# Keeping the broadcast s2 row in PSUM, and transposing through two banks, in a graph-attention and experts kernel

## What was changed

The row `s2_rows` becomes a PSUM tensor of four banks. TensorE writes it there once, already scaled by SLOPE through `c2_wide`, and the z pass reads it there; the four evictions on ScalarE and their semaphore go. The other four banks serve the rest of the attention: the transposes of a tile take turns in two of them (`q % 2`), the products in the other two, the values in all four and, for the last four tiles of values, in the two of the products. So the transposes of quarters 2 and 3 wait until quarters 0 and 1 of the same tile have been rounded and their remainders taken, and those of quarters 0 and 1 until quarters 2 and 3 of the tile before have. Before the loop, all eight early transposes come ahead of the s2 products, and the values of the last four tiles ahead of quarters 2 and 3 of the first tile's transposes; the Exp table of ScalarE is loaded right after the first square root.

```diff
         v_full = at("v_full", LOW + 26 * K, [P, T - SPLIT_T, DX])
-        s2_rows = at("s2_rows", LOW + 32 * K, [P, N])
         adj_sb = at("adj_sb", LOW + 40 * K, [P, 2, N])
...
 
-        bank = [ctx.enter_context(nc.psum_tensor(f"bank{i}", [P, BANK], F32)) for i in range(8)]
-        turn_bank, attn_bank, wide_bank, value_bank = bank[0:4], bank[4:6], bank[6:8], bank[4:8]
-        early_bank = bank[0:6]
-        h_bank, y_bank, xt_bank = bank[0:4], bank[4:6], bank[6:8]
+        bank = [ctx.enter_context(nc.psum_tensor(f"bank{i}", [P, BANK], F32)) for i in range(4)]
+        s2_rows = ctx.enter_context(nc.psum_tensor("s2_rows", [P, N], F32))
+        s2_bank = [s2_rows[:, c * BANK:(c + 1) * BANK] for c in range(QUADS)]
+        turn_bank, attn_bank, early_bank = bank[0:2], bank[2:4], bank[0:4]
+        rows_bank, wide_bank = s2_bank, bank[0:2]
+        h_bank, y_bank, xt_bank = s2_bank, bank[2:4], bank[0:2]
+
+        def value_bank(t):
+            return bank[t % 4] if t < T - 4 else bank[2 + t % 2]
 
...
                 if q == FULL_Q:
-                    copy(pt_full[:, :], turn_bank[q][:, :]).then_inc(pt_full_ready, 1)
+                    copy(pt_full[:, :], turn_bank[q % 2][:, :]).then_inc(pt_full_ready, 1)
                 else:
-                    copy(pt_hi[:, q, :], turn_bank[q][:, :]).then_inc(pt_hi_ready, 1)
+                    copy(pt_hi[:, q, :], turn_bank[q % 2][:, :]).then_inc(pt_hi_ready, 1)
 
...
             square_root(1, slice(0, T))
+            act.wait_ge(consts, CONSTS)
+            preload(ACT.Exp, 0)
             act.wait_ge(centre_ready, 1)
...
                 act.wait_ge(xt_turned, unit + 1)
-                copy(xn_t_hi[:, unit % DB, unit // DB * BANK:(unit // DB + 1) * BANK], early_bank[unit % 6][:, :])\
+                copy(xn_t_hi[:, unit % DB, unit // DB * BANK:(unit // DB + 1) * BANK], early_bank[unit % 4][:, :])\
                     .then_inc(xn_t_rounded, 1)
-            for c in range(QUADS):
-                if c == 2:
-                    preload(ACT.Exp, 0)
-                act.wait_ge(s2_psum, c + 1)
-                act.activation(s2_rows[:, c * BANK:(c + 1) * BANK], wide_bank[c % 2][:, :], ACT.Copy, scale=SLOPE)\
-                    .then_inc(s2_ready, 1)
-
 
...
                 dst = v_hi[:, t, 0:D] if t < SPLIT_T else v_full[:, t - SPLIT_T, 0:D]
-                copy(dst, value_bank[t % 4][:, 0:D]).then_inc(v_hi_ready, 1)
+                copy(dst, value_bank(t)[:, 0:D]).then_inc(v_hi_ready, 1)
 
...
             for b in range(DB):
-                vec.tensor_scalar(c2_wide[:, b, :], ones[:, :], c2_cols[:, b:b + 1], None, ALU.mult)\
+                vec.tensor_scalar(c2_wide[:, b, :], ones[:, :], c2_cols[:, b:b + 1], SLOPE, ALU.mult, ALU.mult)\
                     .then_inc(c_ready, 1)
...
                 vec.wait_ge(xn_t_rounded, unit + 1)
-                vec.tensor_tensor(xn_t_lo[blocks], early_bank[unit % 6][:, :], xn_t_hi[blocks].bitcast(F32),
+                vec.tensor_tensor(xn_t_lo[blocks], early_bank[unit % 4][:, :], xn_t_hi[blocks].bitcast(F32),
                                   ALU.subtract).then_inc(xn_t_ready, 1)
...
                 vec.wait_ge(pt_hi_ready, FULL_Q * t + q + 1)
-                vec.tensor_tensor(pt_lo[:, q, :], turn_bank[q][:, :], pt_hi[:, q, :].bitcast(F32), ALU.subtract)\
+                vec.tensor_tensor(pt_lo[:, q, :], turn_bank[q % 2][:, :], pt_hi[:, q, :].bitcast(F32), ALU.subtract)\
                     .then_inc(pt_lo_ready, 1)
...
                 vec.wait_ge(v_hi_ready, t + 1)
-                vec.tensor_scalar(s1_pos[:, t:t + 1], value_bank[t % 4][:, D:D + 1], ab_col[:, :], 1 - SLOPE,
+                vec.tensor_scalar(s1_pos[:, t:t + 1], value_bank(t)[:, D:D + 1], ab_col[:, :], 1 - SLOPE,
                                   ALU.add, ALU.mult).then_inc(s1_ready, 1)
                 if t < SPLIT_T:
-                    vec.tensor_tensor(v_lo[:, t, 0:D], value_bank[t % 4][:, 0:D], v_hi[:, t, 0:D].bitcast(F32),
+                    vec.tensor_tensor(v_lo[:, t, 0:D], value_bank(t)[:, 0:D], v_hi[:, t, 0:D].bitcast(F32),
                                       ALU.subtract).then_inc(v_ready, 1)
...
 
-            vec.wait_ge(s2_ready, QUADS)
+            vec.wait_ge(s2_psum, QUADS)
             masked(0)
...
                 g, b = unit // DB, unit % DB
-                src, banks = (xn2, turn_bank) if stage else (xn, early_bank)
+                src, banks = (xn2, rows_bank) if stage else (xn, early_bank)
                 if b == 0:
...
                     pe.wait_ge(xt_odd if b else xt_even, unit // 2 - 1)
-                elif unit >= 6:
-                    pe.wait_ge(xn_t_ready, unit - 5)
+                elif unit >= 4:
+                    pe.wait_ge(xn_t_ready, unit - 3)
                 for j in range(JQ):
...
 
-            def keep_busy(n, spare_bank=turn_bank[0]):
+            def keep_busy(n, spare_bank=rows_bank[0]):
 
...
                 pe.wait_ge(xn_t_ready, DB * c + DB)
-                if c >= 2:
-                    pe.wait_ge(s2_ready, c - 1)
                 passes = [(left, right, b) for b in range(DB)
...
                 for n, (left, right, b) in enumerate(passes):
-                    mm = pe.matmul(wide_bank[c % 2][:, :], left[:, b, :], right[:, b, c * BANK:(c + 1) * BANK],
+                    mm = pe.matmul(s2_bank[c][:, :], left[:, b, :], right[:, b, c * BANK:(c + 1) * BANK],
                                    start=(n == 0), stop=(n == len(passes) - 1))
...
 
-            for unit in range(6):
+            for unit in range(4):
                 turn_rows(0, unit)
-            keep_busy(WARM_SPLIT, wide_bank[0])
+            keep_busy(WARM_SPLIT)
+            for unit in range(4, DB * QUADS):
+                turn_rows(0, unit)
             pe.wait_ge(c2_ready, 1)
-            spread_rows(0)
-            for b in range(DB):
-                turn_rows(0, 6 + b)
-            for c in range(1, QUADS):
+            for c in range(QUADS):
                 spread_rows(c)
...
 
-                if 2 <= t < 4:
-                    pe.wait_ge(s2_ready, t + 1)
-                if t >= 4:
-                    pe.wait_ge(v_ready, t - 3)
+                if 4 <= t < T - 2:
+                    pe.wait_ge(v_ready, t - 3 if t < T - 4 else t - 1)
+                if t >= T - 2:
+                    pe.wait_ge(v_hi_ready, t - 1)
+                    pe.wait_ge(s1_ready, t - 1)
                 passes = [(left, right, b) for b in range(DB)
...
                 for n, (left, right, b) in enumerate(passes):
-                    pe.matmul(value_bank[t % 4][:, 0:DX], left[:, b, t * P:(t + 1) * P], right[:, b, :],
+                    pe.matmul(value_bank(t)[:, 0:DX], left[:, b, t * P:(t + 1) * P], right[:, b, :],
                               start=(n == 0), stop=False)
-                pe.matmul(value_bank[t % 4][:, 0:D], ones_r[:, :], fcb_parts[:, :], start=False, stop=True)\
+                pe.matmul(value_bank(t)[:, 0:D], ones_r[:, :], fcb_parts[:, :], start=False, stop=True)\
                     .then_inc(v_psum, 1)
...
                     pe.wait_ge(probs_ready, 2 * t + q // 2 + 1)
-                if not isinstance(t, int) or t > 0:
-                    if q == FULL_Q:
-                        pe.wait_ge(pt_full_ready, t)
-                    else:
-                        pe.wait_ge(pt_lo_ready, FULL_Q * (t - 1) + q + 1)
+                if q >= 2:
+                    pe.wait_ge(pt_lo_ready, FULL_Q * t + q - 1)
+                elif isinstance(t, int) and t == 0:
+                    pe.wait_ge(v_ready, T - 8 + q + 1)
+                elif q + 2 == FULL_Q:
+                    pe.wait_ge(pt_full_ready, t)
+                else:
+                    pe.wait_ge(pt_lo_ready, FULL_Q * (t - 1) + q + 3)
                 for j in range(JQ):
                     c = (JQ * q + j) * P
-                    mm = pe.transpose(turn_bank[q][:, j * P:(j + 1) * P], probs[:, par, c:c + P], ident[:, :])
+                    mm = pe.transpose(turn_bank[q % 2][:, j * P:(j + 1) * P], probs[:, par, c:c + P], ident[:, :])
                 mm.then_inc(turned, 1)
...
                 value(t)
-            for q in range(QUADS):
+            for q in range(2):
                 turn(0, 0, q)
...
                 value(t)
+            for q in range(2, QUADS):
+                turn(0, 0, q)
             pe.wait_ge(v_ready, SPLIT_T)
```

More of the change, by code:

```diff
@@ L257, in graph_attention_experts @@
         c2_ready = sem("c2_ready")
-        s2_psum = sem("s2_psum"); s2_ready = sem("s2_ready")
+        s2_psum = sem("s2_psum")
         bias_zero = sem("bias_zero"); bias_hi = sem("bias_hi"); bias_ready = sem("bias_ready")
@@ L513, in evict_turned @@
             eng.wait_ge(xt_turned, DB * QUADS + unit + 1)
-            copy(xn2_t[:, b, g * BANK:(g + 1) * BANK], turn_bank[unit % 4][:, :]).then_inc(done, 1)
+            copy(xn2_t[:, b, g * BANK:(g + 1) * BANK], rows_bank[unit % 4][:, :]).then_inc(done, 1)
         @block.scalar
```

## What the kernel has to compute

```python
def _L0_gnn_ref(h, adj, W, a_w, a_b, fc_w, fc_b):     # h = layernorm(x), (2048, 256)
    s1 = (h @ W[:IN_C]) @ a_w
    s2 = (h @ W[IN_C:]) @ a_w
    e = s1[:, None] + s2[None, :] + a_b                # (2048, 2048)
    e = jnp.where(e >= 0, e, ALPHA * e)                # ALPHA = 0.2
    e = jnp.where(adj > 0, e, NEG_BIG)
    att = jax.nn.softmax(e, axis=1)
    return att @ (h @ fc_w + fc_b)

x = x + _L0_gnn_ref(_layernorm(x), adj, ...)
x = x + _L0_ffn_ref(_layernorm(x)[None], ...)[0]       # 8 experts, top 2
```

## The kernel as it stood

| | |
|---|---|
| time before, median of 3 (lowest, highest) | 499.88 us (499.69, 500.02) |
| profiled execution: its time, its span | 499.0 us, 497.2 us |
| busy share of the span: PE, DVE, ACT, POOL | 94%, 76%, 64%, 51% |
| 110 to 118 us: PE, DVE, ACT, POOL busy | 7.51, 7.93, 6.70, 7.92 of 8.00 us |
| z passes begin at (two tiles apart) | 109.03 and 125.90 us |
| z pass, shortest, median and longest of 16 | 2.279, 2.286, 4.400 us |
| PE waits for `pt_lo` from 62 to 160 us (L1261) | 3.8 us in 11 waits |
| first product of the attention | starts at 53.07 us, after 1.84 us of waiting |

### One profiled run, no edit

One profiled execution on the slowest core, in us unless ns is written; L12 is line 12 of the kernel. 1 busy time (PEld: TensorE's weight loads), 2 busy tenths in 40 slices (PEclk: granted clock), 3 DMA queues, 4 the chain that ended last, 5 costly groups with the idle time before them and its releaser, 6 DMA issues.

```text
span 497.2 us, 10725 instructions
## 1 busy us (share of the span) xinstructions
PE 466.6 (94%) x3569; PEld 438.1 (88%) x3569; DVE 378.0 (76%) x624; ACT 319.5 (64%) x550; POOL 254.1 (51%) x235
## 2 busy tenths in 40 slices
PE   7699899999999999986999999999999999999992
PEld 7678799898989994976999999999999999999982
DVE  5989699999999463883698878787777777656670
ACT  1576778877887754102686666666666666679980
POOL 2329578877977600076325555555555544456312
PEclk9899899999999999997999999999999999999997
DMA  7425345634557009972102222212222222222000
GB/s 252 166 81 184 124 175 201 232 148 153 227 203 261 1 1 310 350 230 64 44 11 46 42 42 40 42 35 38 43 40 39 41 34 30 38 42 35 14 5 0
DMA packets 28401, 50.52 MB, mean 102 GB/s; under 512 B 3618, under 2 KB 23028, under 8 KB 26324
## 3 DMA queue, kind: packets, MB, share of 16 engines
q1 hardware_dynamic: 20884, 40.83, 23.3%
q0 software_dynamic: 7488, 9.32, 10.8%
HBM read 41.74 MB, written 9.31 MB: 103 GB/s over the span
## 4 chain that ended last, share of the span: by engine, by line
PE 49%; DMA 1%; DVE 1%; issue 1%; ACT 0%; POOLq 0%; POOL 0%; DVEq 0%; ACTq 0%
PE bank L1418 22%; PE bank L1380 18%; PE bank L1397 5%; PE bank L1363 2%; PE bank L1423 2%; DMA x_rows<-xn_dram,gather_now 1%; DMA out<-y_sb,add_now 1%; POOLq L67 0%; DVE h_lo L1123 0%; DVE w_lo L1098 0%; DVE w_lo L1078 0%; DVE h_hi L1121 0%; ACT w_hi L519 0%; POOL x_rows L468 0%; ACT y_sb L733 0%
## 5 line engine op out<-in xcount | busy, mean ns | idle before, releaser
L484 POOL DMA_INDIRECT out<-y_sb,add_now x39 | 71.5, 1834 | 108.3 <-ACT y_sb L733 91.5
L723 ACT ACTIVATE h_full<-bank,b_cols 128x256 f32<-128x256 f32 (+1 forms) x184 | 69.5, 445 | 50.8 <-DVE h_lo L1123 48.5
L434 POOL TENSOR_TENSOR z<-z,relu_part 128x1024 f32<-128x1024 f32 x32 | 91.3, 2865 | 7.4 <-ACT relu_part L545 7.0
L519 ACT ACTIVATE w_hi<-w_sb 128x1024 fp32r x76 | 78.1, 1058 | 15.8 <-PE bank L1380 13.6
L1418 PE MATMUL bank<-w_hi,h_hi 128*128 128x256 f32 x304 | 86.6, 285 | 0.9 <-DVE w_lo L1098 0.9
L1418 PE MATMUL bank<-w_lo,h_hi 128*128 128x256 f32 x304 | 86.0, 283 | 0.0
L1418 PE MATMUL bank<-w_hi,h_lo 128*128 128x256 f32 x304 | 85.9, 283 | 0.0
L1380 PE MATMUL bank<-xt_hi,w_hi 128*128 128x256 f32 x256 | 74.7, 292 | 0.0
L1380 PE MATMUL bank<-xt_hi,w_lo 128*128 128x256 f32 x256 | 73.3, 286 | 0.0
L1380 PE MATMUL bank<-xt_lo,w_hi 128*128 128x256 f32 x256 | 73.2, 286 | 0.0
L1098 DVE TENSOR_TENSOR w_lo<-w_sb,w_hi 128x1024 fp32r<-128x1024 f32 x44 | 51.9, 1222 | 22.8 <-ACT w_hi L519 22.8
(11 more groups left out here) (204 smaller groups left out, 1080.7 us busy)
## 6 DMA issues: line engine op xcount, KB each, us to landing
adj_sb<-adj SPq DMA_DIRECT2D x16, 1024.0 KB, 4.8
w_sb<-L_ffn_W SPq DMA_DIRECT2D x16, 512.0 KB, 5.6
w_sb<-L_ffn_W SPq DMA_DIRECT2D x8, 1024.0 KB, 12.3
x_sb<-x SPq DMA_DIRECT2D x4, 512.0 KB, 5.6
out<-x_sb SPq DMA_DIRECT2D x4, 512.0 KB, 6.1
xn_dram<-xn SPq DMA_DIRECT2D x4, 512.0 KB, 5.4
x_rows<-xn_dram,gather_now POOLq DMA_INDIRECT x39, 2.8
out<-y_sb,add_now POOLq DMA_INDIRECT x39, 3.9
```

Source lines behind the costliest of these rows:

```text
L434: pool.tensor_tensor(z[:, par, cols], z[:, par, cols], relu_part[:, cols], ALU.add)\
L484: pool.indirect_dma_start(out=out, out_offset=bass.IndirectOffsetOnAxis(ap=add_now[:, par, h:h + 1], axis=0), in_=y_sb[:, par, h, :], in_o ...
L519: return act.activation(dst, src, ACT.Copy)
L723: act.activation(h_full[:, b % 2, i * n:(i + 1) * n], h_bank[k][:, i * n:(i + 1) * n], ACT.Relu, bias=b1_cols[:, bass.ds(e * FB + m * b + ...
```

## On the chip

The kernel needs nearly the same time, 0.46% more.

| | before | changed |
|---|---|---|
| median of 20 runs each (lowest, highest) | 499.73 us (497.45, 501.65) | 502.09 us (500.50, 503.50) |
| ratio to before, 95% interval | | 1.0046 [1.0031, 1.0062] |
| profiled execution: span | 497.2 us | 500.3 us |

The account below looks back on a forecast made before the run. VectorE set the attention's period before; afterwards a ring through two transpose banks would, at 8.3 to 8.4 us per tile. Minus 0.6 us there, plus about 0.4 and 0.7 ahead of the loop: net plus 0.5, 500.4 us, range 497.0 to 503.5.

Parts of the forecast that it names:

- the ring: Attention: quarter 3 transposes, quarter 0 transposes, relu half, GpSimd's add, mask, second remainder, back to quarter 3; 8.3 to 8.4 us.
- The start: Ahead of the loop: late s2 products cost about 0.4 us, last values and first tile's third remainder about 0.7 us more.
- the loop: Attention tiles: 8.3 to 8.4 us each against 8.43 before; over some 13 tiles, minus 0.6 us.
- The freed time: Attention: a z pass from PSUM holds nobody up beside GpSimd, freeing well over 1 us of VectorE per tile.
- The other side: Attention: the mask gets in ahead of GpSimd's add, the period falls to about 7.9 us, the time to about 495 us.
- The reverse: Attention: a z pass from PSUM still excludes GpSimd, adding about 1.7 us to the period; time passes 515 us.
- two delays of the first products: Ahead of the loop: s2 products behind all transposes, about 0.4 us; last values and first tile's third remainder, about 0.7 us.
- The s2 products: Ahead of the loop: they start behind all early transposes, which costs about 0.4 us.

## Afterwards

### Why the prediction was right, and which of its terms were mis-sized

**The outcome and its cause.** A kernel 0.5 us slower was forecast, 500.4 us in a range of 497.0 to 503.5; it is 2.3 us slower, 502.09 us. The main cause is the ring that the two transpose banks close: reading s2 from PSUM shortens VectorE's work, but a tile takes 8.50 us against 8.43 before, where it could take 7.82. With one link of the ring cut, VectorE's mask moved behind the second remainder, the kernel with two banks took 494.15 us. So the ring takes back all of the gain. The loss on top has three parts in the profiles: 1.21 us up to the first tile's last-quarter products, 1.34 us in the first turn of the ring, and 0.77 us in the tiles behind it. The start can make up for it: with only the fourth mask of the start moved behind the values, which takes out 1.8 us of waiting, the kernel took 499.38 us, the time of the kernel before (ratio 1.0005 [0.9988, 1.0022]). The measured time lies 1.7 us above the forecast and inside its wide range; in the profiles two of its terms, the loop and the start, are off by about 1.4 us each, both towards a slower kernel.

**The freed time: right.** The forecast said that a z pass from PSUM would hold nobody up. Sixteen z passes took 2.275 to 2.286 us beside GpSimd, where before they took up to 4.400, and GpSimd's add of 4.04 us became 2.39. The Trainium skill bears on it in its page "SBUF — State Buffer", section "SBUF: two separate sides": VectorE with two SBUF inputs and a GpSimd operation that reads SBUF exclude each other for a whole instruction. This trace agrees: an add that began at 109.50 during a z pass ended at 113.54, 2.30 us after the z pass did. Its page "VectorE: DVE Perf Modes", section "The perf-mode tier table", gives 2293 ns for an fp32 `tensor_tensor` of 2048 columns in SBUF and no faster mode for PSUM. The z pass is another instruction, an add with a row maximum, and the trace has 2.28 us for it with s2 in either place.

**The worth of the freed time: large, and shown.** With the z pass from PSUM and four transpose banks (s2 cut to one bank that is read four times) the kernel took 494.29 us, and a tile 7.82 us. That kernel leaves out three quarters of s2 and keeps the number and size of the operations on it.

**The ring: right, its size within 0.1 us.** With two banks the transposes of quarter 3 wait for the second remainder, and that closes a ring: transposes of quarter 3, those of quarter 0, ScalarE's relu half, GpSimd's add, VectorE's mask, the second remainder of the next tile, and again the transposes of quarter 3. It was summed to 8.3 to 8.4 us per tile from durations before. In the changed kernel its links are, for the tile at 109.36: 1.13 us to ScalarE's relu half, 1.14 for it, 0.09 to GpSimd, 2.39 for the add (ends at 114.11), 1.01 to the remainder, 0.73 to TensorE, and 1.93 to the next transposes of quarter 0, together 8.42 us. That is the period of before (8.43 us), so these links by themselves neither gain nor lose. Into tiles 4, 6, 8 and 10 the last link was about 0.2 us longer (2.12 us in the profile lines at 107.24 and 109.36), which makes 8.6 us; the 0.2 us stand between the transposes of quarter 3 and the first product behind them (0.59 to 0.62 us instead of 0.41). These are the four places where the two-tile loop of the program starts its next turn, and four times 0.2 us is the loop's whole loss. In the kernels without a wait there (four transpose banks, or the mask moved) the distance is 0.36 us in every tile. The cause of the 0.2 us is open: the profile puts it down to a remainder, but by the program that product waits for one that was done long before. Eleven tiles thus cost 0.77 us where 0.6 us over 13 tiles had been forecast as a gain.

**The other side: its price right.** The forecast named, as the strongest way to a faster kernel, that the mask gets in ahead of GpSimd's add: the ring would then take about 7.9 us and the kernel about 495 us. In the kernel as changed the mask waited for the add, so this side did not come about, and a mask ahead of the add was not tested. With the mask moved behind the second remainder, the ring no longer passes through mask and add, and the kernel took 494.15 us at 7.82 us per tile (ratio to before 0.9892 [0.9861, 0.9923]). That is the period of the kernel with four banks as well, so TensorE's own work sets it and not what is left of the ring. The reverse, a z pass that still excludes GpSimd, was put at 1.7 us more per tile and past 515 us. With s2 back in SBUF under two transpose banks nine of twelve tiles took 9.4 to 10.2 us, the other three 11.6 us or more, and the kernel 527.32 us.

**The start: the term that was mis-sized.** About 1.1 us was forecast for it; the last-quarter products of the second tile start 2.55 us later than before (71.05 against 68.50 us). The step that was short is the one that counted the start as two delays of the first products and left out what they meet.

- The first turn of the ring was put at nothing. It makes TensorE wait 1.47 us at 64.92 us, where later turns have 0.38 us, and the marks of the first two tiles stand 9.51 us apart instead of 8.17. This belongs to the ring: with the start's mask moved they are still 9.51 us apart, with the loop's mask moved 7.82 us.
- The lag of the first tile is 1.21 us and near the forecast by luck. The first product of the attention starts 1.94 us later (55.01 against 53.07 us), but in the kernel before the stretch behind it ran partly at half clock (granted 0.50 from 54 to 56 us) and in the changed one at full clock.
- Of the 1.94 us, the wait itself is no more than before (1.99 against 1.84 us). What is new is that two tiles of values and eight transposes, 3.39 us, stand behind it instead of ahead of it.
- The s2 products were put at 0.4 us. The last of them starts 1.95 us later (31.52 against 29.57 us) and the first z pass 1.31 us later (32.05 against 30.74 us): the evictions that are gone give some 0.6 us back, where the forecast said that they leave no critical path shorter. With six banks for the early transposes alone the kernel took 502.28 us, because TensorE idled 3.41 us ahead of those products and then ran them at half clock. With that idle time filled as well it took 501.14 us, some 1.0 us less than the changed kernel, which is not clear of the noise.

How the gain of the moved start mask divides between the wait and the clock behind it is open, and so is what the same move would do to the kernel before.

### What to carry to other kernels

When an operand's move to PSUM frees an engine, ask what else used the banks: two buffers instead of four turned a remainder that was wanted by a later product into one that was wanted about 2.5 us earlier (at 112.31 instead of 114.79 us, where the product stood without its wait, in the tile of before), and closed a ring through four engines. Sum the ring's links from the trace before and compare the sum with the period of the engine that should become the limit; then look for a link that needs not be in it, such as work for a later tile that stands ahead of the awaited result in an in-order queue. Check the start in the same way: a steady state whose period is fixed by a ring hands a delay of the start on undiminished (the lag of 2.55 us at the second tile was 3.32 us at the end), and the first turn of the ring can cost more than the later ones. Look at what stands behind a wait, and not only at its length.

### What the runs showed of the hardware

The same wait on TensorE did not always have the same price. After 1.99 us of waiting near 50 us the changed kernel went on at the full 2.4 GHz level (granted 1.00), while the kernel with the mask behind the second remainder, with the same wait of 1.99 us, ran at the 1.2 GHz level until 57 to 58 us. Six kernels have a wait of 1.84 to 2.00 us there, and the changed kernel is the only one whose profile shows no lower level behind it. Windows of TensorE in the kernel with the mask behind the second remainder (us, busy and count, granted clock, DMA share, GB/s):

```profile
50.00:52.00 2.00, 0.63 (x3) 0.71 0.64 184
52.00:54.00 2.00, 2.00 (x8) 0.50 0.97 408
54.00:56.00 2.00, 2.00 (x9) 0.50 0.48 195
56.00:58.00 2.00, 2.00 (x13) 0.59 0.00 0
```

Its mark of tile 0 is at 63.09 us against 61.54 in the changed kernel, and it ended 8 us earlier all the same. Waits of 3.4 to 4.0 us ahead of the s2 products were followed by the lower level in all six profiles that have one (the changed kernel, the ones with four transpose banks, with s2 in SBUF, with six early banks, and with either mask moved). Behind a wait of 1.61 us in the kernel before, and of 0.97 us with the idle time filled, the clock stayed at 1.00.
